# Graph attention layer: masked logarithms kept in DRAM, output passes moved off VectorE, and an ordered start

## What was changed

- Only the first head masks the logarithms, on VectorE; SyncE writes each masked tile back to DRAM, and the later heads load them masked.
- SyncE issues two of a tile's four block transfers and ScalarE the other two. At a head's start VectorE's order of the g splits shifts by one.
- add_v for all ten tiles is done ahead of the last head. For the first six tiles ScalarE normalizes (by scale and bias) and GpSimd multiplies with gamma and adds x and beta; before, VectorE did both in two passes a tile.
- At the start SyncE loads the first two matrices in pieces in the order of use, the second matrix's first quarter excepted (ScalarE's queue). VectorE makes one of the first two high parts, and TensorE multiplies the first quarter pass by pass (all high x high first). Wv is loaded after the biases, the ranges' transposes come after the second quarter, and add_eye and two splits come after the ranges' flags. There are 15 warm-up matmuls, not 14.

```diff
@@ fold_and_count, sync
-            m, h = LOADS[0]
-            sp.dma_start(raw[0][:, 0, :], io[NAMES[m]][h][:, 0, :]).then_inc(first_in[0][0], 16)
+            load_part(0, 0)
             sp.dma_start(dst_i[:, :], io["dst"]).then_inc(dst_in, 16)
-            sp.dma_start(raw[0][:, 1:KT, :], io[NAMES[m]][h][:, 1:KT, :]).then_inc(first_in[0][1], 16)
-            load(2)
+            for k in (1, 2):
+                for n in range(2):
+                    load_part(n, k)
             for n, name in enumerate(("bq", "bk", "bv", "bs")):
                 sp.dma_start(bias[:, n, :], io[name]).then_inc(bias_in, 16)
+            load(2)
             load(3)
@@ fold_and_count, scalar
-            act.dma_start(raw[1][:, 1:KT, :], io[NAMES[m]][h][:, 1:KT, :]).then_inc(first_in[1][1], 16)
@@ fold_and_count, vector
+            dve.wait_ge(first_in[1][0], 16)
+            nc.vector.tensor_copy(w_hi[1][:, 0, :], raw[1][:, 0, :]).then_inc(first_q, 1)
             first_lo_of(0)
...
-            add_eye()
-            split_lo(2)
             dve.wait_ge(gt_done, 1)
...
+            add_eye()
+            split_lo(2)
+            split_lo(3)
@@ fold_and_count, tensor
-            for c in range(KT):
+            pe.wait_ge(first_hi, 1)
+            pe.wait_ge(first_q, 1)
+            for m in range(KT):
+                nc.tensor.matmul(bps[m][:, :], w_hi[1][:, 0, m * P:(m + 1) * P], w_hi[0][:, 0, :], start=True,
+                                 stop=False, skip_group_check=True)
+            pe.wait_ge(first_lo, 1)
...
+            for c in range(1, KT):
                 pe.wait_ge(first_lo, 2 * c + 2)
...
-                if c == 0:
+                if c == 1:
@@ attend, sync
+        def send_blocks(engine, a, quarters):
+            for k in quarters:
+                engine.dma_start(by_col[a][:, k, :, :].rearrange("p s c -> p (s c)"),
+                                 blocks[32 * k:32 * k + 32, :, :, :].rearrange("a j s c -> a j (s c)")
+                                 ).then_inc(col_in[a], 16)
...
+                send_blocks(sp, a, (0, 1))
+
+            for t in range(NT):
+                if t > 0:
+
+                    sp.wait_ge(logs_back, 16 * t)
+                load_logs(t, t)
+                if t > 0:
+                    to_columns(t - 1, (t - 1) % 2)
+                sp.wait_ge(masked, t + 1)
+                sp.dma_start(dram["L"][t * P:(t + 1) * P, 0:N], logs[:, :]).then_inc(logs_back, 16)
+            to_columns(NT - 1, (NT - 1) % 2)
+            sp.wait_ge(logs_back, 16 * NT)
+            with sp.Fori(1, H) as h:
@@ attend, gpsimd
+            for t in range(SOON):
+                pool.wait_ge(normed, t + 1)
+                nc.gpsimd.tensor_tensor(y[:, t, :], y[:, t, :], gamma[:, :], ALU.mult).then_inc(gamma_done, 1)
+                pool.wait_ge(gamma_done, t + 1)
+                nc.gpsimd.tensor_tensor(y[:, t, :], y[:, t, :], x[:, t, :], ALU.add).then_inc(soon_ready, 1)
@@ attend, scalar
+            def to_columns(n, a):
+                act.wait_ge(t_done, n + 2)
+                act.wait_ge(pt_lo, 3 * n + 3)
+                send_blocks(act, a, (2, 3))
...
+            def normalize(t):
+                act.wait_ge(scale_done, 1 if t < BATCHES[0][1] else 2)
+                nc.scalar.activation(y[:, t, :], y[:, t, :], ACT.Identity, bias=nmr[:, t:t + 1], scale=rstd[:, t:t + 1]
+                                     ).then_inc(normed, 1)
...
                 step(t, NT * h + t, (NT * h + t) // 2, t % 2)
+                for k in {5: (0, 1), 6: (2, 3), 7: (4, 5)}.get(t, ()):
+                    normalize(k)
@@ attend, vector
-                nc.vector.scalar_tensor_tensor(out=logs[:, :], in0=logs[:, :], scalar=NONE_SCALE, in1=logs[:, :],
-                                               op0=ALU.mult, op1=ALU.min).then_inc(masked, 1)
+                if isinstance(n, int) and n < NT:
+
+                    nc.vector.scalar_tensor_tensor(out=logs[:, :], in0=logs[:, :], scalar=NONE_SCALE, in1=logs[:, :],
+                                                   op0=ALU.mult, op1=ALU.min).then_inc(masked, 1)
+                    dve.wait_ge(masked, n + 1)
...
+            for t in range(NT):
+                add_v(t)
+            dve.wait_ge(yb_done, NT)
             h = H - 1
             start_head(h)
...
-                    finish(0)
-                    finish(1)
```

More of the change, by code:

```diff
@@ L47 @@
 CONSTS = 8
-HT_AT = 111040
-WARM = 14
+HT_AT = 111104
+WARM = 15
 SCALE = float(D) ** -0.5
@@ L61 @@
 X_PARTS = [(0, NT // 2), (NT // 2, NT - 1)]
+PARTS = [(0, 1), (1, 2), (2, KT)]
 TG = [(0, 4), (4, 8), (8, NT)]
@@ L213, in fold_and_count @@
         raw_in = [sem(f"raw_in{j}") for j in range(RAWS)]
-        first_in = [[sem(f"first_in{j}{c}") for c in range(2)] for j in range(2)]
+        first_in = [[sem(f"first_in{j}{c}") for c in range(3)] for j in range(2)]
         pad_done, consts, tiny_done, zero_done = sem("pad_done"), sem("consts"), sem("tiny_done"), sem("zero_done")
@@ L219, in fold_and_count @@
         h_done, gt_read = sem("h_done"), sem("gt_read")
-        first_hi, first_lo, w_hi_done, w_lo_done, eye_added = (sem("first_hi"), sem("first_lo"), sem("w_hi_done"),
+        first_hi, first_q, first_lo, w_hi_done, w_lo_done, eye_added = (sem("first_hi"), sem("first_q"), sem("first_lo"), sem("w_hi_done"),
                                                                sem("w_lo_done"), sem("eye_added"))
@@ L261, in store_logs, with load_part @@
                 sp.dma_start(rows, logs[r % LOG_SLOTS][:, :, :]).then_inc(logs_stored[r % LOG_SLOTS], 16)
-            m, h = LOADS[0]
-            sp.dma_start(raw[0][:, 0, :], io[NAMES[m]][h][:, 0, :]).then_inc(first_in[0][0], 16)
+            def load_part(n, k):
+                m, h = LOADS[n]
+                a, b = PARTS[k]
+                sp.dma_start(raw[n][:, a:b, :], io[NAMES[m]][h][:, a:b, :]).then_inc(first_in[n][k], 16)
+            load_part(0, 0)
             sp.dma_start(dst_i[:, :], io["dst"]).then_inc(dst_in, 16)
-            sp.dma_start(raw[0][:, 1:KT, :], io[NAMES[m]][h][:, 1:KT, :]).then_inc(first_in[0][1], 16)
-            load(2)
+            for k in (1, 2):
+                for n in range(2):
+                    load_part(n, k)
             for n, name in enumerate(("bq", "bk", "bv", "bs")):
                 sp.dma_start(bias[:, n, :], io[name]).then_inc(bias_in, 16)
+            load(2)
             load(3)
@@ L394, in scalar @@
             act.dma_start(raw[1][:, 0, :], io[NAMES[m]][h][:, 0, :]).then_inc(first_in[1][0], 16)
-            act.dma_start(raw[1][:, 1:KT, :], io[NAMES[m]][h][:, 1:KT, :]).then_inc(first_in[1][1], 16)
             for c in range(KT):
-                for n in range(2):
-                    act.wait_ge(first_in[n][min(c, 1)], 16)
+                for n in range(2 if c else 1):
+                    act.wait_ge(first_in[n][min(c, 2)], 16)
                     nc.scalar.copy(w_hi[n][:, c, :], raw[n][:, c, :]).then_inc(first_hi, 1)
@@ L442, in first_lo_of @@
                 for n in range(2):
-                    dve.wait_ge(first_hi, 2 * c + n + 1)
+                    if (c, n) == (0, 1):
+                        dve.wait_ge(first_q, 1)
+                    else:
+                        dve.wait_ge(first_hi, 2 * c + n if c else 1)
                     nc.vector.tensor_tensor(w_lo[n][:, c, :], raw[n][:, c, :], w_hi[n][:, c, :].bitcast(F32),
@@ L711, in tensor @@
                 nc.tensor.matmul(wbank[0][:, 0:KW * SB], zero16[:, 0:P], zero16[:, :], start=True, stop=True)
-            for c in range(KT):
+            pe.wait_ge(first_hi, 1)
[4 more added lines that the diff above has]
+            pe.wait_ge(first_lo, 1)
+            for m in range(KT):
+                nc.tensor.matmul(bps[m][:, :], w_hi[1][:, 0, m * P:(m + 1) * P], w_lo[0][:, 0, :], start=False,
+                                 stop=False, skip_group_check=True)
+            pe.wait_ge(first_lo, 2)
+            for m in range(KT):
+                nc.tensor.matmul(bps[m][:, :], w_lo[1][:, 0, m * P:(m + 1) * P], w_hi[0][:, 0, :], start=False,
+                                 stop=False, skip_group_check=True)
+            for c in range(1, KT):
                 pe.wait_ge(first_lo, 2 * c + 2)
                 for m in range(KT):
-                    last = chunk_of(bps[m][:, :], QM, KM, 0, m, c, c == 0, c == KT - 1)
+                    last = chunk_of(bps[m][:, :], QM, KM, 0, m, c, False, c == KT - 1)
                     if c == KT - 1:
                         last.then_inc(m0_done, 1)
-                if c == 0:
+                if c == 1:
                     pe.wait_ge(consts, 1)
@@ L795, in attend @@
         rstd = sb("rstd2", [P, NT], F32)
+        nmr = sb("nmr2", [P, NT], F32)
         x = keep["x_late"]
@@ L802, in attend @@
         m_in, a_in, logs_in, row_in, x_in = sem("m_in"), sem("a_in"), sem("logs_arrived"), sem("row_in2"), sem("x_in2")
-        logs_used = sem("logs_used")
+        logs_used, logs_back = sem("logs_used"), sem("logs_back")
```

(67 more changed lines are left out.)

2 lines of the change are left out of this document (removed).

## The computation

```python
def _L0_gnn_ref(x, edge_index, Wq, bq, Wk, bk, Wv, bv, Wskip, bskip, Wlin, blin, gamma, beta):
    N, IN_DIM, OUT_DIM, H = (1024, 512, 512, 4)
    HC = H * OUT_DIM
    n = x.shape[0]                       # 1250
    src, dst = (edge_index[0], edge_index[1])          # 41250 edges, sorted by dst
    q = (x @ Wq + bq).reshape(n, H, OUT_DIM)
    k = (x @ Wk + bk).reshape(n, H, OUT_DIM)
    v = (x @ Wv + bv).reshape(n, H, OUT_DIM)
    alpha = jnp.einsum('ehc,ehc->eh', q[dst], k[src]) / np.sqrt(OUT_DIM)
    amax = jax.ops.segment_max(alpha, dst, num_segments=n)
    ex = jnp.exp(alpha - amax[dst])
    denom = jax.ops.segment_sum(ex, dst, num_segments=n)
    attn = ex / denom[dst]
    msg = attn[:, :, None] * v[src]
    agg = jax.ops.segment_sum(msg, dst, num_segments=n).reshape(n, HC)
    x_attn = agg + x @ Wskip + bskip
    x_lin = x_attn @ Wlin + blin
    h = x_lin + x_attn[:, :OUT_DIM]
    mu = jnp.mean(h, axis=-1, keepdims=True)
    var = jnp.mean((h - mu) ** 2, axis=-1, keepdims=True)
    return gamma * (h - mu) / jnp.sqrt(var + 1e-05) + beta

# h = jnp.maximum(_layernorm(x), 0.0);  result: x + _L0_gnn_ref(h, ...)
```

## Where the time went without the edit

| what | value |
|---|---|
| median of 3 runs (lowest to highest) | 1073.74 us (1072.88 to 1073.99) |
| profiled execution, its span | 1070.87 us, 1069.1 us |
| busy PE, DVE, ACT, POOL | 1028.3, 609.4, 318.5, 44.8 us |
| granted TensorE clock, share of full: 60 to 1000 us, 1000 to 1040 us, 1040 to 1060 us | 1.00, 0.91, 0.83 |
| pitch of 512-column and of 226-column matmuls at the full clock | 0.23, 0.11 us |
| PE waits over the whole span: for pt_lo (L1155), for g_lo (L1145), for the first w_lo (L444), for w_lo (L449) | 18.3, 5.2, 4.1, 1.7 us |
| the part of the pt_lo waits between 400 and 880 us | 4.1 us in 3 waits |
| block transfers of a tile, four issues by SyncE | 2.6 us of issuing, 3.1 us from an issue to landing |
| load of one tile's logarithms | 3.8 us from issue to landing |
| last matmul to the end of the span | 6.1 us |

### Profiler output for the unedited kernel

One profiled execution on the slowest core, in us unless ns is written; L12 is line 12 of the kernel. 1 busy time (PEld: TensorE's weight loads), 2 busy tenths in 40 slices (PEclk: granted clock), 3 DMA queues, 4 the chain that ended last, 5 costly groups with the idle time before them and its releaser, 6 DMA issues. The chain is left out here.

```text
span 1069.1 us, 15320 instructions
## 1 busy us (share of the span) xinstructions
PE 1028.3 (96%) x5177; PEld 831.9 (78%) x5177; DVE 609.4 (57%) x976; ACT 318.5 (30%) x495; POOL 44.8 (4%) x120
## 2 busy tenths in 40 slices
PE   7899999999999999999999999999999999989895
PEld 5677777787878888788788878878888787878674
DVE  5698876533145666512566662246666414677776
ACT  4434355421322222332222223222222332213312
POOL 1100100000000000000000000000000000500000
PEclk9999999999999999999999999999999999999898
DMA  8676553211113333301333340123333201432234
GB/s 295 203 251 195 160 191 117 82 50 40 40 49 111 83 92 95 98 0 55 103 91 95 97 99 22 39 88 97 97 94 88 61 0 48 144 97 76 69 87 131
DMA packets 53165, 105.06 MB, mean 98 GB/s; under 512 B 5711, under 2 KB 36681, under 8 KB 49798
## 3 DMA queue, kind: packets, MB, share of 16 engines
q1 hardware_dynamic: 51142, 93.63, 29.9%
q0 software_dynamic: 1696, 9.90, 2.6%
q10 hardware_dynamic: 288, 1.05, 0.3%
HBM read 60.97 MB, written 17.38 MB: 73 GB/s over the span
## 5 line engine op out<-in xcount | busy, mean ns | idle before, releaser
L73 PE MATMUL wps<-g_hi,pt_hi 128*128 128x512 f32 (+1 forms) x400 | 159.4, 399 | 18.3 <-DVE pt_lo L1155 18.3
L75 PE MATMUL sps<-hT_hi,qt_lo 128*128 128x512 f32 (+1 forms) x480 | 170.4, 355 | 0.0
L74 PE MATMUL sps<-hT_lo,qt_hi 128*128 128x512 f32 (+1 forms) x480 | 170.4, 355 | 0.0
L73 PE MATMUL sps<-hT_hi,qt_hi 128*128 128x512 f32 (+1 forms) x480 | 169.9, 354 | 0.0
L74 PE MATMUL wps<-g_lo,pt_hi 128*128 128x512 f32 (+1 forms) x400 | 157.7, 394 | 0.0
L75 PE MATMUL wps<-g_hi,pt_lo 128*128 128x512 f32 (+1 forms) x400 | 157.2, 393 | 0.0
L1030 ACT CAST pt_hi<-by_col 128x512 fp32r<-128x512 f32 (+1 forms) x120 | 59.2, 547 | 245.2 <-DMA by_col<-blocks 238.0
L1155 DVE TENSOR_TENSOR pt_lo<-by_col,pt_hi 128x512 fp32r<-128x512 f32 (+1 forms) x120 | 67.9, 616 | 110.7 <-ACT pt_hi L1030 109.8
L1139 DVE STREAM_TRANSPOSE blocks<-probs 128x1280 f32<-128x1280 f32 x40 | 98.6, 2465 | 33.1 <-ACT probs L1018 30.0
L73 PEld LDWEIGHTS wps<-g_hi,pt_hi 128*128 128x128 f32 (+1 forms) x400 | 76.2, 191 | 36.0 <-DVE pt_lo L1155 21.1
L73 PEld LDWEIGHTS sps<-hT_hi,qt_hi 128*128 128x128 f32 x480 | 90.7, 189 | 16.3
(11 more groups left out here) (224 smaller groups left out, 1520.3 us busy)
## 6 DMA issues: line engine op xcount, KB each, us to landing
by_col<-blocks SPq DMA_DIRECT2D x160, 160.0 KB, 3.1
logs_in<-log_counts SPq DMA_DIRECT2D x40, 625.0 KB, 3.8
log_counts<-log_round SPq DMA_DIRECT2D x40, 157.0 KB, 2.9
raw<-in_Wv SPq DMA_DIRECT2D x4, 1024.0 KB, 6.0
raw<-in_Ws SPq DMA_DIRECT2D x4, 1024.0 KB, 6.2
M_all<-m_out SPq DMA_DIRECT2D x16, 256.0 KB, 3.7
A_all<-o_a SPq DMA_DIRECT2D x16, 256.0 KB, 4.7
a_raw<-A_all POOLq DMA_DIRECT2D x4, 1024.0 KB, 5.1
```

Of the source, the lines that this page charges most:

```text
L73: nc.tensor.matmul(out, l_hi, r_hi, start=start, stop=False, skip_group_check=True)
L74: nc.tensor.matmul(out, l_hi, r_lo, start=False, stop=False, skip_group_check=True)
L75: return nc.tensor.matmul(out, l_lo, r_hi, start=False, stop=stop, skip_group_check=True)
```

## A guess before measuring

TensorE was taken to bound nearly all of the kernel, with the change acting where it does not. The sum was 1073.7 - 15.5 - 3 - 2 = 1053.2 us, forecast as 1054.5 us because some waits would reappear, range 1048 to 1063 us.

## Timing with the edit

Run time went down by 0.63%.

The changed kernel takes 1066.32 us as the median of 4 runs (1064.90 to 1068.45), the kernel before 1073.70 us in 4 runs. The ratio is 0.9937 with a 95% interval of 0.9923 to 0.9951: 7.4 us faster, where 19 us were forecast. The profiled execution took 1068.45 us (span 1066.7 us).

What follows compares the result with a forecast made beforehand.

Steps and rivals of the forecast that it cites:

- The last head: Last head: add_v and output passes leave VectorE's round, blocks issue sooner, last masks go; 19.5 us less 4 us, 15.5 us gained.
- the wait ahead of the last two tiles: Last head: wait of up to 6.3 us goes, as the chain starts 3.8 us sooner and loses a 1.44 us mask pass.
- the three long rounds: Last head, rounds of 17.5 us with four output passes: TensorE's 13.7 us would rule, saving 3 x 3.8 us.
- three others: Last head, rounds of 14.3 us without output passes: TensorE's 13.7 us would rule, saving 3 x 0.6 us.
- The round without those passes: Last head: VectorE's serial round becomes about 12.0 us, so TensorE's 13.7 us of work a tile rules.
- GpSimd's passes beside VectorE, and ScalarE's normalizing next to its table loads: Last head: 4 us taken off the 19.5 us gain for these two, leaving 15.5 us.
- The first head's write-back: First head: writing the masked logarithms back to DRAM lands in slack, with no term in the sum.
- the strongest way to slower: First head: write-back delays block transfers 3.8 us in ten tiles, GpSimd stretches VectorE's round to 17.5 us; about 1090 us; slower 0.03.
- Copying g: ScalarE's copies of g now wait behind its transfer issues, so their waits stay; no gain counted.
- The waits for pt_lo in the first three heads: First three heads: of 4.1 us of waits for pt_lo, shorter chains remove about 3 us.
- The start: Start: multiplying by passes begins about 1.1 us sooner and the 0.95 us second-quarter wait goes; 2 us gained in all.
- The slow matmuls: Start: the shorter pause after the warm-up may spare some slow matmuls; counted within the start's 2 us.

## Review

### Why the prediction was right in sign and wrong in size

The main cause of the small gain: in the profiled executions the change gives about 19 us at the start and in the last head, and two new losses take most of it back, 17 us in the first three heads. With the masked tiles' write-back merely issued after the block transfers had landed, the changed kernel took 1052.6 us instead of 1066.3 us; with ScalarE's copy of one block of g merely put ahead of its transfer issues, it took 1052.5 us; with both, 1040.4 us, 33 us under the kernel before.

- **The last head (said: 15.5 us, from taking add_v and the output passes off VectorE's round, issuing blocks from two queues, and dropping the last masks).** The total was met: 15.5 us in the two traces, end included. The mechanism holds too: rounds of 17.5 us became 13.61 us (the last long one 14.12 us), and the wait ahead of the last two tiles, 6.3 us before, is 1.5 us. That the number fits is in part luck. The forecast was 19.5 us less 4 us, and it counted the three long rounds (11.4 us), three others (1.8 us) and that wait (6.3 us). The rows give 11.0 us for the long rounds, 3.1 us for the others, 1.6 us of it in the second tile, which was not in the sum, and only 1.6 us for the last two maxima and the end. The wait was VectorE's lag of the long rounds, met by TensorE at the end: in the kernel before TensorE was busy without a gap from 1020 to 1040 us while VectorE's round took 17.3 us, and the wait came behind. So the sum had one loss twice; its 19.5 us is more than the 14.2 us that TensorE waited there at all. A deduction that was itself too high hid that. Waits for pt_lo account for 10.9 us of the 15.5 us (14.2 to 3.3 us); of the rest, the clock is the likely larger part (granted 0.83 from 1000 to 1020 and from 1040 to 1060 us before, 1.00 after), which no run separates. The parts of the change were not run one by one, so their shares are argued from the trace. The split of the block transfers is one of them: with all four back on SyncE the last head and the end took 7.4 us more than with both repairs.
- **The round without those passes (said: about 12.0 us).** A little low by its own rows: 17.5 less 0.75, 3.0 and 1.3 us is 12.45 us, and 14.3 less 0.75 and 1.3 us is 12.25 us. It changed nothing, as TensorE's 13.6 us rules either way.
- **GpSimd's passes beside VectorE, and ScalarE's normalizing next to its table loads (said: 4 us).** Too high. Two rounds that hold multiplies and adds of the six early tiles are 13.61 and 14.12 us. In the second, one pass of VectorE took 1.78 us instead of 0.68 us, and the exponential started 3.3 us after the start of the row maximum instead of 2.2 us, behind two normalizing passes and two table loads on ScalarE. What did cost was there before too: GpSimd's ten adds of beta, at the last head's second tile (below).
- **The first head's write-back (said: it lands in slack).** This is the first step that failed. Its own chain does fit: load, mask and store take less than a round. But the store moves 625 KB while the blocks that TensorE waits for are under way. From the first block issue to their use it took 7.0 us, with the write-back held until they had landed 4.7 us. The round was 15.24 us instead of TensorE's 13.6 us, and at the head's end TensorE waited 4.4 us. I had named this as the strongest way to slower, at 3.8 us for each of ten tiles, and given it almost no weight; it was worth 13.7 us.
- **It needed the other part of the change to do so.** In the kernel before, where one queue issues all the blocks ahead of the write-back, adding the write-back alone gave 1069.8 against 1072.8 us. Splitting the block transfers over two queues let SyncE issue the write-back 1.7 us instead of 2.7 us after the first block, while ScalarE's share was still in its other queue. The Trainium skill states on its page "DMA: Bandwidth & Descriptors", section "Queues, rings and completion order", that each transfer engine goes round-robin between the queue rows it has work for. The traces agree in so far as the blocks lose 2.3 us with two queues and 0.9 us with one. They do not single this out: the earlier issue alone might do the same, no run has two queues and the later issue at 2.7 us, and nothing here times single packets.
- **Copying g (said: its waits stay, 5.2 us in all).** This is the second step that failed. I saw that the copy now stands behind transfer issues on ScalarE, but not that it costs TensorE a wait of 2.3 us and a lower clock behind it. The waits grew to 8.5 us. The step from the first to the second maximum grew from 22.55 to 24.9 us in three heads, 7 us. Nor would the waits have stayed without the split: with the write-back alone put into the kernel before, they vanish in the three heads that no longer mask, and the step there is 21.2 to 21.3 us. With the copy ahead of the issues it is 20.8 us in all four heads, so the repair was worth 13.8 us.
- **The waits for pt_lo in the first three heads (said: 3 us less).** The mechanism holds in the second and third: the last maximum follows the one before it by 6.9 us instead of 8.1 us, as a mask pass is gone. In the first head the sign was wrong, for the reason above.
- **The start (said: 2 us).** Too low: 3.8 us in the traces. The first product started 2.25 us earlier, not 1.1 us, since ScalarE had its piece at 5.73 us instead of 6.77 us as well, and the wait of 0.95 us went as forecast. The slow matmuls were not spared: the first eight products still take 3.55 us (6.52 to 10.07 us), some 0.44 us each, although the granted clock reads 1.00 there.
- **Not in the prediction at all: the address.** The change moves the transposed input 64 bytes up in SBUF (the constant HT_AT, in a line that the diff above leaves out). That number alone, put into the kernel before, gave 3.0 us (1072.96 to 1069.99 us), in the rounds where TensorE sets the pace. So of the measured 7.4 us, 3.0 us can come from a line that looks like bookkeeping.

The measured 1066.3 us lies 3 us above the range of 1048 to 1063 us. The sum had no row behind two of its terms, the write-back (slack) and the copies of g (waits stay), and there it went wrong by 13.7 us and by 7 us. The miss would have been larger without two gains that it did not count, 3.0 us from the address and 1.8 us more at the start.

### What to carry to other kernels

A transfer that has slack of its own can still be harmful: ask what else is on the transfer engines in the microseconds after its issue, and hold it back with a wait until the critical transfer has landed; here one such line was worth 13.7 us. Before a compute engine is given transfers to issue, list what it must do in the time in which it waits and issues: a copy that frees a PSUM bank belongs ahead of that. And two changes that each can gain (the write-back: 3 us in the kernel before; the second queue: 7.4 us in the last head and the end, once both losses are mended) can cost together, so price a change by the queues and engines it shares with its neighbours.

### What the runs showed of the hardware

- **A matmul's speed depended on where its moving operand starts.** With the fp32r moving operand hT (the transposed input) 64 bytes higher in SBUF, the scores matmuls of 512 columns started 0.227 us apart instead of 0.233 us, and 13.61 against 13.77 us a round came of it. The numbers 111040 and 111104 in the kernel are the size of the space left below hT, which itself lies behind other tensors, so they are not its address and no rule of alignment can be read from them; only these two places were tried. The matmuls with m as the weights and the same moving operand were 0.233 to 0.235 us apart in both.
- **Losses behind a TensorE wait.** A wait of 2.3 us was followed by about 3 us of matmuls 0.43 us apart. Waits of 1.1 to 1.4 us in the tiles of the first head were followed by none: from 320 to 440 us the granted clock reads 1.00 throughout. The length of the wait alone does not decide. In the run without the write-back, the same wait at the start of the second and of the third head went one way and the other (timeline of TensorE, and stretches as above):

```profile
510.33 0.50 PE L76 MATMUL wps<-a_hi,hT_hi 128*128 128x512 f32 x1 [2.33 <-DVE g_lo L1205]
...
510.00:513.00 3.00, 2.67 (x11) 2.17 (x12) 2.58 (x6) 0.04 (x1) 0.00 (x0) 1.00 0.32 97
...
707.45 0.80 PE L76 MATMUL wps<-a_hi,hT_hi 128*128 128x512 f32 x1 [2.35 <-DVE g_lo L1205]
...
707.00:710.00 3.00, 2.55 (x6) 2.07 (x7) 2.69 (x6) 0.16 (x1) 0.00 (x0) 0.57 0.37 111
```

The step from the first to the second maximum was 23.4 us in the second head and 25.0 us in the third, so the lower clock cost about 1.6 us.
- **GpSimd slows some VectorE passes and not others.** In the last head of the changed kernel, VectorE's splits beside GpSimd's adds (timelines of VectorE and of GpSimd):

```profile
944.00 4.75 DVE L1228 TENSOR_TENSOR pt_lo<-by_col,pt_hi 128x512 fp32r<-128x512 f32 x3 [3.11 <-ACT pt_hi L1089]
...
960.68 1.63 DVE L1228 TENSOR_TENSOR pt_lo<-by_col,pt_hi 128x512 fp32r<-128x512 f32 x3 [4.30 <-ACT pt_hi L1089]
...
936.25 13.65 POOL L951 TENSOR_TENSOR x_late<-x_late,beta 128x512 f32<-128x512 f32 x10 [8.04 <-DMA x_late<-in_x]
```

Three splits took 4.75 us beside the adds and 1.63 us without them, and the round was 16.06 us. The transpose in the same stretch (one input from SBUF) took 2.48 us, about what it takes elsewhere. The Trainium skill, page "GPSIMD Engine Reference", section "1. Specifications", says that GpSimd's SBUF interfaces are shared with VectorE, with contention where a VectorE instruction has two SBUF inputs. By that rule the split should suffer and the transpose should not, and the trace agrees.
